# Dense build of a graph network: the mark of absent edges as a relu of counts on ScalarE, and clamped wait values

**Trace summary.** How to read it: one execution, slowest core, us unless ns; L and a number is a source line. 1 busy time by engine, 2 the same in 40 slices (tenths; PEclk the granted TensorE clock), 3 DMA queues, 4 the chain that set the end, 5 groups by cost and what they waited for, 6 DMA issues and landing times. The chain is left out here.

```text
span 8745.1 us, 178963 instructions
## 1 busy us (share of the span) xinstructions
PE 6104.3 (70%) x53418; PEld 5137.0 (59%) x53419; DVE 5536.3 (63%) x16562; ACT 3756.5 (43%) x8315; POOL 3951.0 (45%) x3723
## 2 busy tenths in 40 slices
PE   2222236665576767699999488888885888888677
PEld 2222214555576766577776377777764777777567
DVE  7444426987565655444444588888886888887712
ACT  1111102677465655345444355554543455554410
POOL 2777722788100000477775255555543555555300
PEclk9999998877788888899999799999987999999788
DMA  4111140233232222233335011111131111111355
GB/s 165 53 52 52 52 154 26 99 113 112 93 128 84 106 106 84 63 75 74 73 72 50 25 38 37 38 38 37 37 30 34 37 38 37 37 38 36 23 190 196
DMA packets 472946, 619.50 MB, mean 71 GB/s; under 512 B 283561, under 2 KB 381654, under 8 KB 453588
## 3 DMA queue, kind: packets, MB, share of 16 engines
q1 hardware_dynamic: 362948, 414.53, 14.4%
q0 software_dynamic: 109568, 200.53, 10.8%
HBM read 468.42 MB, written 146.37 MB: 70 GB/s over the span
## 5 line engine op out<-in xcount | busy, mean ns | idle before, releaser
L976 POOL DMA_INDIRECT rows<-source_table,idxb x2640 | 2548.5, 965 | 3037.4 <-ACT idxb L996 1315.4
L1589 DVE CUSTOM_DVE_ANT_0 junk<-pen,ps_top 128x512 f32<-128x512 f32 x1760 | 1136.5, 683 | 143.5 <-PE ps_top L1745 142.8
L360 POOL DMA_INDIRECT records<-recb,idxb x784 | 764.7, 975 | 256.3 <-issue 247.2
L772 PE MATMUL ps_cells<-hot 128*128 128x128 bf16 x4608 | 517.4, 258 | 315.2 <-ACT ps_cells L789 181.4
L1745 PE MATMUL ps_top<-srow,sel 128*128 128x128 bf16 x7040 | 622.8, 223 | 125.3 <-ACT srow L1649 92.3
L388 PE MATMUL ps_g<-hott 64*128 64x128 bf16 x784 | 101.0, 307 | 720.7 <-ACT hott L404 716.6
L772 PEld LDWEIGHTS ps_cells<-hot 128*128 128x128 bf16 x4608 | 386.2, 117 | 368.3 <-issue 354.1
L1745 PEld LDWEIGHTS ps_top<-srow,sel 128*128 128x128 bf16 x7040 | 450.1, 104 | 232.8 <-issue 153.4
L1708 PEld LDWEIGHTS ps_e<-ident,rows 128*128 128x128 f32 x3520 | 521.3, 213 | 77.5 <-issue 19.0
L1081 PE MATMUL ps_acc<-rows,pt 128*128 128x131 f32 x3750 | 559.9, 296 | 0.0
L1002 PE MATMUL ps_tgt<-identb,dlob 128*128 128x128 bf16 x2640 | 340.6, 230 | 276.0 <-issue 172.2
(11 more groups left out here) (311 smaller groups left out, 15351.8 us busy)
## 6 DMA issues: line engine op xcount, KB each, us to landing
logs<-log_counts SPq DMA_DIRECT2D x75, 1600.0 KB
wt<-edge_weights SPq DMA_DIRECT2D x50, 1600.0 KB
rows<-source_table,idxb POOLq DMA_INDIRECT x2640
edge_weights<-both SPq DMA_DIRECT2D x125, 320.0 KB, 2.8
log_counts<-none SPq DMA_DIRECT2D x125, 320.0 KB, 2.2
records<-blank SPq DMA_DIRECT2D x16, 1870.0 KB
feat<-records SPq DMA_DIRECT2D x220, 128.0 KB, 2.3
rb<-records SPq DMA_DIRECT2D x6, 4352.0 KB
```

What stands on the lines that cost most here:

```text
L360: g.indirect_dma_start(out=recs[:, :], out_offset=bass.IndirectOffsetOnAxis(ap=idxb[k][:, t:t + 1], axis=0), in_=recb[k][:, t, :], in_offs ...
L772: pe.matmul(tile[:, 0:P], hot[k][:, 0, j // 2, :, j % 2], hot[k][:, m, j // 2, :, j % 2], start=False, stop=m == 4, skip_group_check=True)
L976: g.indirect_dma_start(out=rows[r][:, k, :], out_offset=None, in_=table, in_offset=bass.IndirectOffsetOnAxis(ap=idxb[r][:, k:k + 1], axis= ...
L1589: ve.tensor_tensor_reduce(out=junk[h % 2][:, :], in0=pen[mk][:, :], in1=ps_top[h % 2][:, :], scale=1.0, scalar=-BIG, op0=ALU.add, op1=ALU.max,
```

**Starting point.**

| what | value |
|---|---|
| median of 3 runs | 8738.02 us (8731.17 to 8740.7) |
| span of the profiled execution | 8745.1 us |
| mean granted TensorE clock | 0.904 |
| busy in the whole span: PE, DVE, ACT, POOL | 70%, 63%, 43%, 45% |
| dense build, first one-hot operation to last group, roughly | 1407 to 2240 us |

**Computes.**

```python
e = leaky_relu((h @ a_src[l])[src] + (h @ a_dst[l])[dst], SLOPE)
m = segment_max(e, dst)
p = exp(e - m[dst])
s = segment_sum(p, dst)
z = segment_sum((p / s[dst])[:, None] * h[src], dst) + b[l]
```

**Patch.** The GpSimd operation that marks the counts of zero is taken out. ScalarE computes the mark instead, from the counts, as relu(BIG/2 - BIG x count) with BIG = 2^100, into new buffers `far`, ahead of the logarithm; GpSimd subtracts it from the logarithm. The semaphore between the two GpSimd operations goes. The wait values on TensorE (four per batch) and ScalarE (five per group) are loaded by one register load and each is then raised to at least 1 by a register operation.

```diff
@@ buffers
         tiny = sb("tiny", [P, 1])
+        half = sb("half", [P, 1])
+        far = [sb(f"far{r}", [P, RUN, P]) for r in range(RUN)]
@@ gpsimd
+                    g.memset(half[:, :], BIG / 2).then_inc(consts, 1)
...
                             g.wait_ge(logged[r], b + 1)
                             g.wait_ge(logs_out[r], b * 16)
                             g.sem_inc(begun, 1)
-                            g.tensor_scalar(none[r][:, :, :], logs[r][:, :, :], -1.0, -BIG, ALU.is_lt, ALU.mult).then_inc(marked, 1)
-                            g.wait_ge(marked, b * (CELLS // RUN) + (r + 1))
-                            g.sem_inc(begun, 1)
-                            g.tensor_tensor(none[r][:, :, :], none[r][:, :, :], logs[r][:, :, :], ALU.add).then_inc(masked[r], 1)
+                            g.tensor_tensor(none[r][:, :, :], logs[r][:, :, :], far[r][:, :, :], ALU.subtract).then_inc(masked[r], 1)
@@ tensor
+                    until = [pe.alloc_register(f"until{j}") for j in range(PB // 4)]
+                    until_raw = [pe.alloc_register(f"until_raw{j}") for j in range(PB // 4)]
...
-                            _, until = nc.values_load_multi_w_load_instructions(
-                                c.until[0:1, bass.ds(n * (PB // 4), PB // 4)], engines=[pe.engine], min_val=1, max_val=NB * CELLS,
-                                skip_runtime_bounds_check_because="a cell's number and one")
+                            pe.load(until_raw, c.until[0:1, bass.ds(n * (PB // 4), PB // 4)])
+                            for to, of in zip(until, until_raw):
+                                pe.reg_alu(to, of, 1, ALU.max)
@@ scalar
                         def log(r):
+                            act.activation(far[r][:, :, :], both[r][:, :, 1, :], ACT.Relu, bias=half[:, 0:1], scale=-BIG)
                             act.activation(logs[r][:, :, :], both[r][:, :, 1, :], ACT.Ln, bias=tiny[:, 0:1]).then_inc(logged[r], 1)
...
-                                _, last = nc.values_load_multi_w_load_instructions(
-                                    c.last[0:1, bass.ds(b * CELLS + u, RUN)], engines=[act.engine], min_val=1, max_val=PAIRS,
-                                    skip_runtime_bounds_check_because="the number of pairs before a cell's end")
+                                act.load(last_raw, c.last[0:1, bass.ds(b * CELLS + u, RUN)])
+                                for to, of in zip(last, last_raw):
+                                    act.reg_alu(to, of, 1, ALU.max)
```

More of the change, by code:

```diff
@@ L688, in dense_tiles @@
         tiny = sb("tiny", [P, 1])
+        half = sb("half", [P, 1])
         both = [sb(f"both{r}", [P, RUN, 2, P]) for r in range(RUN)]
         logs = [sb(f"logs{r}", [P, RUN, P]) for r in range(RUN)]
+        far = [sb(f"far{r}", [P, RUN, P]) for r in range(RUN)]
         none = [sb(f"none{r}", [P, RUN, P]) for r in range(RUN)]
         ps = pb("ps_cells", [P, RUN, 512])
-        with phase(nc, "consts", "hots", "hot_ready", "opened", "paired", "cleared", "copied", "marked", "begun",
+        with phase(nc, "consts", "hots", "hot_ready", "opened", "paired", "cleared", "copied", "begun",
                    *(f"{n}{r}" for n in ("logged", "masked", "sums_out", "logs_out") for r in range(RUN))) as \
-                (consts, hots, hot_ready, opened, paired, cleared, copied, marked, begun, *runs):
+                (consts, hots, hot_ready, opened, paired, cleared, copied, begun, *runs):
             logged, masked, sums_out, logs_out = (runs[n * RUN:(n + 1) * RUN] for n in range(4))
@@ L704, in _ @@
                     g.memset(tiny[:, :], float(2 ** -100)).then_inc(consts, 1)
-                    g.wait_ge(consts, 4)
+                    g.memset(half[:, :], BIG / 2).then_inc(consts, 1)
+                    g.wait_ge(consts, 5)
                     g.affine_select(out=band[:, NB, 1, :], in_=band[:, NB, 1, :], compare_op=ALU.not_equal, fill=1.0,
@@ L713, in _ @@
                             g.sem_inc(begun, 1)
-                            g.tensor_scalar(none[r][:, :, :], logs[r][:, :, :], -1.0, -BIG, ALU.is_lt, ALU.mult).then_inc(marked, 1)
-                            g.wait_ge(marked, b * (CELLS // RUN) + (r + 1))
-                            g.sem_inc(begun, 1)
-                            g.tensor_tensor(none[r][:, :, :], none[r][:, :, :], logs[r][:, :, :], ALU.add).then_inc(masked[r], 1)
+                            g.tensor_tensor(none[r][:, :, :], logs[r][:, :, :], far[r][:, :, :], ALU.subtract).then_inc(masked[r], 1)
                 @block.vector
                 def _(ve):
-                    ve.wait_ge(consts, 5)
+                    ve.wait_ge(consts, 6)
                     def heat(n, k):
@@ L751, in _ @@
                 def _(pe):
-                    pe.wait_ge(consts, 5)
+                    pe.wait_ge(consts, 6)
                     for r in range(RUN):
@@ L778, in _ @@
                 def _(act):
-                    act.wait_ge(consts, 5)
+                    act.wait_ge(consts, 6)
                     act.wait_ge(opened, 1)
@@ L783, in _ @@
                             .then_inc(cleared, 1)
+                    last = [act.alloc_register(f"last{q}") for q in range(RUN)]
+                    last_raw = [act.alloc_register(f"last_raw{q}") for q in range(RUN)]
                     with act.Fori(0, NB) as b:
```

**Effect.** The edit cost 0.66% of the run time.

The changed kernel takes 8789.22 us (median of 4 runs, 8787.61 to 8796.58) against 8737.12 us before (4 runs): a ratio of 1.0066, 95% interval 1.0054 to 1.0078, and 52 us between the medians. The profiled execution's span is 8788.4 us, its mean granted TensorE clock 0.898.

The account below looks back on a forecast made before the run. VectorE was taken to bound the stage early, the TensorE-ScalarE loop late. Relu 37 us late and perhaps 8 mid-stage, register operations 5 to 10, about 2 saved at the tail: about +50 us, 8786 us, range 8745 to 8835.

Parts of the forecast that it names:

- What bounds the stage: Dense build: early VectorE sets the pace, busy 48.67 of 50 us; late TensorE and ScalarE wait for each other.
- The relu: ScalarE, ahead of the logarithm: 0.82 us each, no table load, 60% exposed late, 37 us, plus perhaps 8 mid-stage.
- The register operations: Clamps of wait values in the TensorE and ScalarE loop: guessed 0.1 us a group, 5 to 10 us lost.
- The marking off GpSimd: Removing the 2.35 us marking frees next to nothing, as it does not hold VectorE up: about 2 us saved at the tail.
- The two stretches that the prediction compared: VectorE one-hot operations: two take 2.41 us beside the marking, three take 5.13 around GpSimd's two-tensor operation of 1.80.
- strongest way to no loss: ScalarE's 26 idle us in 100 absorb the relu and VectorE recovers a little: the kernel ends near 8730 us.

**Why the time was foreseen and its parts were not.**

The kernel lost 52 us, and the main cause is the relu on ScalarE. It stands in front of the logarithm, and so ahead of the copies and clears by which TensorE gets its next cells. Added to a kernel that still marked on GpSimd, it cost 35 us (8740.1 to 8775.5); added where GpSimd no longer marked, 38 us (8751.2 to 8789.2). TensorE's wait for clears in the stage grew with it: 172.5 us with neither relu nor removal, 216.9 with the relu alone, 199.6 with the removal alone, 242.2 with the whole change, 289.8 with a second relu.

Point by point:

- **What bounds the stage.** The prediction said that VectorE sets the pace early and that TensorE and ScalarE wait for each other late. That held. The changed kernel is 11 us ahead when 32 of the 96 batches are done (3 of them from an earlier start of the stage), and loses 61 us from there on.
- **The relu.** The prediction took 0.82 us for one, no table load, 60% exposed in the late part and some in the middle, 45 us in all. One took 0.818 us, and 35 to 38 us showed, 35 to 37% of its 102 us. The mechanism was right and the share, an assumption, somewhat high. The Trainium skill, in "ScalarE: Activation LUTs", section "Table sets: the hidden batching unit", states that cheap functions such as relu are in every table set; the trace agrees, with 50 table loads of 1283 ns in the stage before and after.
- **The register operations.** 5 to 10 us were guessed for the clamps of the wait values; with them alone the kernel took 4 us more, with an interval that holds zero.
- **The marking off GpSimd.** This is the step that failed. The prediction said that the marking on GpSimd does not hold VectorE up and that its removal saves about 2 us at the tail. Both halves were wrong.
  - It did hold VectorE up: the one-hot operations of the stage fell from 737 to 657 us. The two stretches that the prediction compared, five operations in all, were too few. A fit to the 192 stretches of one-hot operations in the trace before gives 0.15 us lost per us beside the marking and 0.67 per us beside the two-tensor operation. The marking overlaps them for 316 us, which makes an estimated 48 us. Some 23 us more come from a VectorE with more idle time that meets the two-tensor operation less, for 168 us against 202.
  - And the removal was a cost, of 11 us (8740.1 to 8751.2, no relu) to 14 us (8775.5 to 8789.2, with it). What VectorE gained shows in the first 32 batches only, as 7 to 10 us; the batches after them lost 18 to 27. The traces and two pairs of runs point to the stores. With the marking gone the group's logarithms are ready earlier, and SyncE, which issues its two stores per group in turn, is no longer held up: the store of the sums leaves 0.16 us after the group's last copy instead of 3.1. The stores then fall on the register loads that head each group on ScalarE and each batch on TensorE, and these sit in the same loop as the clears. ScalarE's load rose from a mean of 1.17 to 1.35 us without the relu, and from 1.06 to 1.35 with it. With both stores issued just after that load it fell to 1.08, and the changed kernel went from 8789.2 to 8767.5 us, the one without the relu from 8751.2 to 8721.1.

That the sum came out near the forecast of 8786 is in part luck, as misses made up for each other: the relu was priced 7 to 10 us too high, the clamps a little too high, and the removal 13 to 16 too low.

The prediction's strongest way to no loss, ScalarE's idle time taking up the relu, was real for about two thirds of it.

The lower granted clock does not account for the removal's cost. From 1800 to 2200 us it is 0.73 in the kernel before, 0.69 with the clamps alone, and 0.70 with the marking and the relu both gone; with the relu it is 0.67 with the marking kept and 0.66 without. What is left open is how much of the removal's cost the loads carry. With loads of nearly equal length the kernel without the marking is the faster one by 8 us (8767.5 with its stores moved, against 8775.5 with the marking kept), so with the relu the loads may carry all of it. But the move is a change of its own, and the kernel with the marking kept was not run with its stores moved.

**What to carry to other kernels.**

An engine with 26% of idle time in a stretch can still stand in the loop that sets the pace: price an added operation there by what waits behind it, not by the idle share. Taking work off an engine with slack is no sure gain either, since it moves every transfer and operation that this work released or held back; look at what they now coincide with, small register loads included. Where a change swaps one operation for another, run both halves: here errors of opposite sign hid in a sum that looked right.

**What the runs showed of the hardware.**

A register load that an engine's sequencer makes takes longer while stores are in flight. ScalarE's load of five registers ranged from 537 to 2419 ns in the changed kernel. In the kernel before, its mean was 0.92 us with no store beside it (33 loads) and 1.64 us with two (43 loads). With both stores issued behind the load, the mean in the changed kernel fell from 1.35 to 1.08 us. TensorE's load of 16 registers was never under 1102 ns in the changed kernel and reached 2487. The Trainium skill, in "DMA: Bandwidth & Descriptors", section "Latency and other measured facts", puts the floor of such a load at about 600 ns. The shortest ones here lie below that, 537 ns for ScalarE's five registers and 328 ns for TensorE's load of four, and the measurement decides; in the changed kernel the mean of ScalarE's, 1.35 us, is over twice the 600 ns.

GpSimd's two kinds of operation hold VectorE up by different amounts. By a fit to the traces, a tensor-with-scalar operation cost the one-hot operations 0.15 us per us of overlap in the kernel before, and a two-tensor operation 0.67 us there and 0.64 in the changed kernel.
